# Depthwise convolution on TensorE: two left-over columns moved from the edge to the middle, and a last chunk stored by channel

## Chip, cores and metric

One core of one Trainium2 chip. The metric is device microseconds of one execution, given as the median of three runs of the kernel before: 1214.75 us (1213.81 to 1215.19).

## What is computed

x has 32 images of 384 channels of 56x56 fp32. It is normalised by groups (32 groups of 12 channels, mean and variance over a group's channels and pixels of one image), convolved channel by channel with the sum of five kernels, which all fit into 7x7, and added to x:

```python
def _L0_conv_ref(x, w77, b77, w53, b53, w35, b35, w7w, w7h, w5w, w5h):
    bias = (b77 + b53 + b35)[None, :, None, None]
    return (dwconv(x, w77, 3, 3) + dwconv(x, w53, 2, 1) + dwconv(x, w35, 1, 2)
            + dwconv(dwconv(x, w7w, 0, 3), w7h, 3, 0)
            + dwconv(dwconv(x, w5w, 0, 2), w5h, 2, 0) + bias)

# _gn: (g - mean) / sqrt(var + 1e-5) over 32 groups of channels
x = x + _L0_conv_ref(_gn(x), ...)
```

## The kernel before

**Tiling.** A channel of all images stands on 128 partitions: partition 4b + q holds quarter q of image b, 14 rows and 3 more above and below (IR = 20 rows of W = 56 pixels). TensorE multiplies over the partitions, so a channel is first transposed. Its 56 columns are cut into NT = 9 tiles of TW = 6 columns, 120 values each (20 rows by 6 columns), and REST = 2 columns that fill no tile. Tile t has the columns from W - (t+1)\*TW on, so tile 0 is at the right edge, tile 8 has columns 2 to 7, and the rest is columns 0 and 1.

**One channel on TensorE.** `transpose` (L801, L804) turns nine tiles of fp32 and one fp16 block of the rest (`zr`: the two columns as high part, high part again and low part, 3x40 = 120 values) into PSUM (`tps`). `convolve` then takes each transposed tile as weights, and a band of the channel's taps as the moving operand: a tile of 6 columns reaches OW = 12 columns of the output (3 more on each side), by 14 rows, so 168 moving columns for one matmul. There are three passes over the tiles: the high parts of data with the high and low parts of the taps (L832), and the low parts of the data (`xL`, L843) with the high parts of the taps. The output row is cut in two halves, each in a PSUM bank of its own (`cps`): half 0 gets tiles 0 to 3, half 1 gets tiles 4 to 8 and the rest (L836). A tile at the edge of the image doesn't need all 12 columns. The list `spans` says for each tile at which column of its half it begins and how many it writes:

```python
                reach = W - (t + 1) * TW - PAD

                col = reach - HALVES[h][0] + LEFT[h]
                spans[h].append((t, col, min(OW, PITCHES[h] - col)))
```

Tile 0 at the right edge writes 10 columns (128x14x10, 140 moving columns), all others 12. At the left edge tile 8 begins at column -1 of the image, for which half 1 has a spare column (LEFT = (0, 1)). The rest writes RW + 1 = 6 columns, 84 moving columns.

**The other engines, per channel.** ScalarE (ACT) normalises tiles 0 to 5 into `z` (L558), copies the transposed high parts to fp16 (`xT`, L565) and scales half 1 into `y` (L571). GpSimd (POOL) normalises tiles 6 to 8 (L463), once in four channels also the rest (L473 to L484), fixes the halo rows (L455) and adds `y` to x (L534). VectorE (DVE) makes the low parts `xL` (L688), adds half 0 to x (L695) and takes the statistics of later groups (`bns`, L660). The orders are written by hand in the `steps` functions. Channels are counted n = 12g + i; TensorE transposes channel n + 2 before it convolves channel n, waits with half 0 of n for `first_done` of n - 1 (DVE) and with half 1 for `y_ready` of n - 1 (ACT).

**Bands.** Taps are prepared on chip in the first 20 us, saved to DRAM (`taps_strip`, `rest_strip`, `bias_strip`; the function `save` on SyncE's queue, SP) and loaded as bands for four channels at a time. Each of the 96 loads of the rest's band (`rband`, L322) has 120 rows of 14 x 4 x 6 fp16 values. On SP's queue `save` stands ahead of the load of group 1's first chunk of x. DVE takes the statistics of that chunk before its first `low`.

**The end.** Results are stored in chunks of four channels, one transfer for each quarter of the images. The last chunk is stored in pieces:

```python
    LAST_PIECES = ((0, 2), (2, 3), (3, 4))
```

The first two channels go as four transfers, the third as four, the last as four, of which two on SP's queue and two on ScalarE's.

Of the kernel before, what the change touches and what calls it, by code (L numbers as in the profile page):

```python
# [5 lines left out]
def bass_groupnorm_dwconv_kernel(nc: bass.Bass, x, w77, b77, w53, b53, w35, b35, w7w, w7h, w5w, w5h, out):  # L6
    fp32 = mybir.dt.float32
    fp16 = mybir.dt.float16
# [5 lines left out]
    P = 128  # L14
# [20 lines left out]
    RW = REST + PAD  # L35
# [8 lines left out]
    OW = TW + 2 * PAD  # L44
    CHUNK = 4
# [3 lines left out]
    RLINE = CHUNK * (RW + 1)  # L49
# [31 lines left out]
    LAST_PIECES = ((0, 2), (2, 3), (3, 4))  # L81
# [22 lines left out]
    with ctx:  # L104
# [7 lines left out]
        with ExitStack() as early:  # L112
            def sb_early(name, shape, dt):
                return early.enter_context(nc.sbuf_tensor(name, shape, dt))

            k77 = sb_early("k77", [NB, CHUNK, TAPS, TAPS], fp32)
            k53 = sb_early("k53", [NB, CHUNK, 5, 3], fp32)
            k35 = sb_early("k35", [NB, CHUNK, 3, 5], fp32)
            k7w = sb_early("k7w", [NB, CHUNK, 7], fp32)
            k7h = sb_early("k7h", [NB, CHUNK, 7], fp32)  # L120
            k5w = sb_early("k5w", [NB, CHUNK, 5], fp32)
            k5h = sb_early("k5h", [NB, CHUNK, 5], fp32)
            bia = sb_early("bia", [NB, 3, CHUNK], fp32)
# [9 lines left out]
            rstrip = sb_early("rstrip", [NB, 3, REST, IR, CHUNK, RW + 1], fp16)  # L133
            bstrip = sb_early("bstrip", [NB, 2, ROWS, CHUNK, 2, OW], fp16)
        band = sb("band", [P, NCH, ROWS, CHUNK, 2, OW], fp16)
        rband = sb("rband", [P, NCH, ROWS, CHUNK, RW + 1], fp16)
# [116 lines left out]

        def x_tiles(slot, i, t0, t1):
            rows = xin[:, slot, i, :].rearrange("p (r w) -> p r w", w=W)[:, :, W - t1 * TW:W - t0 * TW]
            return rows.rearrange("p r (t c) -> p t r c", c=TW)
# [73 lines left out]

        @block.sync
        def _(sp):
# [44 lines left out]
            def steps(g):  # L377
                for k in range(NCH):
# [5 lines left out]
                    if last_group(g) and k == NCH - 1:  # L384
                        for i0, i1 in LAST_PIECES:
                            n = g * CG + k * CHUNK + i1 - 1
                            if n < LAST:
                                sp.wait_ge(sum_done, n + 1)
                                store(sp, g, k, i0, i1)
                            else:  # L390
                                sp.wait_ge(first_done, LAST + 2)
                                store(sp, g, k, i0, i1, range(Q // 2))
                        continue
# [12 lines left out]
            for k in range(NCH):  # L406
                more = len(LAST_PIECES) - 1 if k == NCH - 1 else 0
                sp.wait_ge(x_stored[k], (GROUPS + more) * (16 * Q))

        @block.gpsimd  # L410
        def _(pool):
# [10 lines left out]
            def zero_slot(j):  # L422
# [10 lines left out]
            nc.gpsimd.tensor_copy(xT[CONST_AT:P, :, 0:(NT - 1) * P],  # L433
                                  ones_at[CONST_AT:P, 0:1].unsqueeze(2).to_broadcast([P - CONST_AT, 3, (NT - 1) * P]))
            nc.gpsimd.tensor_copy(xT[CONST_AT:P, :, (NT - 1) * P:NT * P],
                                  ones_at[CONST_AT:P, 1:2].unsqueeze(2).to_broadcast([P - CONST_AT, 3, P])).then_inc(const_ready, 1)
# [6 lines left out]
            for part, kind in enumerate((0, 1, 0)):  # L443
                for w in range(REST):
                    taps = strip[:, IR - TAPS:, :, kind, OW - TAPS + PAD - w:]
                    filled = nc.gpsimd.tensor_copy(rstrip[:, part, w, IR - TAPS:, :, 1:1 + TAPS - PAD + w], taps)  # L446
# [19 lines left out]
            def rest_high(g, k):  # L466
# [5 lines left out]
                rows = xin[:, g % XRING, k * CHUNK:(k + 1) * CHUNK, :].rearrange("p i (r w) -> p i r w", w=W)[:, :, :, 0:REST]  # L472
# [76 lines left out]
        def _(act):  # L549
# [80 lines left out]
            store(act, GROUPS - 1, NCH - 1, *LAST_PIECES[-1], range(Q // 2, Q))  # L630
# [158 lines left out]
        def _(pe):  # L789
# [22 lines left out]
            for t in range(NT):  # L812
                h = 0 if t < NT_FIRST else 1
                reach = W - (t + 1) * TW - PAD

                col = reach - HALVES[h][0] + LEFT[h]
                spans[h].append((t, col, min(OW, PITCHES[h] - col)))

            def convolve(g, i, share):
# [4 lines left out]
                for h in range(2):  # L824
# [5 lines left out]
                    for part in range(2):  # L830
                        for t, col, cols in spans[h]:
                            nc.tensor.matmul(dst[:, :, col:col + cols], xT[0:KB, i % 3, t * P:(t + 1) * P],  # L832
                                             mats[part][:, :, 0:cols], start=(t, part) == (spans[h][0][0], 0), stop=False,
                                             skip_group_check=True)
                    if h == 1:
                        nc.tensor.matmul(dst[:, :, 0:RW + 1], xT[0:KR, i % 3, NT * P:(NT + 1) * P], rest, start=False, stop=False,  # L836
# [5 lines left out]
                    for t, col, cols in spans[h]:  # L842
                        last = nc.tensor.matmul(dst[:, :, col:col + cols], xL[0:KB, i % 3, t * P:(t + 1) * P],  # L843
                                                mats[0][:, :, 0:cols], start=False, stop=t == spans[h][-1][0],
# [62 lines left out]
```

## Time and profile before

| | |
|---|---|
| median of 3 runs | 1214.75 us (1213.81 to 1215.19) |
| the profiled execution's own time | 1217.68 us |
| its span, first to last instruction | 1215.57 us (shown as 1215.6) |
| PE busy | 1173.0 us, 96% |
| DVE busy | 1133.8 us, 93% |
| ACT, POOL busy | 1036.9 us (85%), 1043.0 us (86%) |
| DMA | 396.18 MB, mean 326 GB/s |
| mean granted TensorE clock | 0.997 |

Shares are of the span. A matmul's record is its whole passage (some 235 ns), while the next begins long before it ends: the pace of TensorE is read from starts, and the chain of waits lists such pieces, start to start. "x8" after a piece is the number of instructions in it.

### The profile page before, as it was taken

What the parts mean: (1) busy time and instruction counts of PE and PEld (TensorE: products, weight loads), DVE (VectorE), ACT (ScalarE), POOL (GpSimd) and SP (SyncE); (2) the same over time, 40 slices, a digit from 0 to 9 for tenths busy, and PEclk for the clock granted to TensorE, in tenths of its full rate; (3) what the DMA queues carried; (4) which work ended last, traced back from release to release, by engine and by line L of the source; (5) the groups of instructions that cost most, each with busy time, mean ns of one, the idle gap of its engine ahead of it and who ended that gap; (6) DMA issues with size and microseconds to landing.
All of it is one profiled execution on the core that took longest, in us unless ns stands there. A gap on an engine that the chain in (4) does not pass through costs nothing.

```text
span 1215.6 us, 37860 instructions
## 1 busy us (share of the span) xinstructions
PE 1173.0 (96%) x14676; PEld 1170.5 (96%) x14676; DVE 1133.8 (93%) x1724; ACT 1036.9 (85%) x1195; POOL 1043.0 (86%) x1463
## 2 busy tenths in 40 slices
PE   0799999999999999999999999999999999999997
PEld 0799999999999999999999999999999999999997
DVE  6799999999999999999999999999999999999965
ACT  2688888888888888888888888888888888888886
POOL 5688888888888888888988888988888988888985
PEclk9999999999999999999999999999999999999999
DMA  9999999999999999899999999999999999999544
GB/s 303 337 350 330 344 334 343 333 342 348 329 343 336 346 331 345 328 348 332 343 333 340 333 348 329 348 328 347 335 341 336 340 339 338 338 336 343 197 184 160
DMA packets 139493, 396.18 MB, mean 326 GB/s; under 512 B 19402, under 2 KB 31147, under 8 KB 139316
## 3 DMA queue, kind: packets, MB, share of 16 engines
q1 hardware_dynamic: 138324, 393.41, 88.7%
q8 instruction: 117, 1.92, 0.6%
q10 hardware_dynamic: 992, 0.36, 0.1%
q14 instruction: 60, 0.49, 0.1%
HBM read 238.13 MB, written 155.58 MB: 324 GB/s over the span
## 4 chain that ended last, share of the span: by engine, by line
PE 92%; DVE 4%; DMA 1%; SPq 1%; ACT 0%; issue 0%; POOL 0%; DVEq 0%; ACTq 0%; POOLq 0%
PE cps L832 39%; PE tps L804 30%; PE cps L843 20%; DVE bns L660 2%; PE tps L801 2%; DMA xin<-in_x_dram 1%; PE cps L836 1%; DVE xL L688 1%; DVE xin L695 1%; PE cps L851 0%; SPq L339 0%; ACT xT L565 0%; POOL rstrip L446 0%; SPq L357 0%; ACT z L558 0%
## 5 line engine op out<-in xcount | busy, mean ns | idle before, releaser
L832 PE MATMUL cps<-band,xT 122*128 122x168 f16 (+1 forms) x6912 | 619.6, 234 | 5.2 <-DVE xin L695 1.7
L688 DVE TENSOR_TENSOR xL<-tps,xT 120x1152 f16<-120x1152 f32 x384 | 519.6, 1353 | 34.0 <-ACT xT L565 13.4
L534 POOL TENSOR_TENSOR xin<-xin,y 128x490 f32<-128x490 f32 x383 | 437.0, 1141 | 108.9 <-ACT y L571 101.3
L832 PEld LDWEIGHTS cps<-band,xT 122*128 122x128 f16 x6912 | 506.7, 97 | 6.8 <-issue 2.7
L565 ACT ACTIVATE xT<-tps 120x1280 f16<-120x1280 f32 x384 | 469.9, 1224 | 7.2 <-PE tps L801 7.2
L804 PE MATMUL tps<-ident,z 128*120 128x128 f32 x3456 | 441.2, 273 | 0.6 <-ACT z L558 0.6
L660 DVE BATCH_NORM_STATS2 bns<-xin 128x6 f32<-128x448 f32 x672 | 386.2, 613 | 11.5 <-DMA xin<-in_x_dram 11.5
L558 ACT ACTIVATE z<-xin,norm 128x720 f32<-128x720 f32 x384 | 377.1, 982 | 0.5 <-POOL xin L455 0.4
L804 PEld LDWEIGHTS tps<-ident,z 128*120 128x120 f32 x3456 | 375.3, 138 | 0.9 <-ACT z L558 0.9
L843 PE MATMUL cps<-band,xL 122*128 122x168 f16 (+1 forms) x3456 | 373.6, 234 | 2.5 <-DVE xL L688 2.5
L571 ACT ACTIVATE y<-cps,chan 128x490 f32<-128x490 f32 x383 | 256.9, 671 | 138.2 <-PE cps L843 138.2
L843 PEld LDWEIGHTS cps<-band,xL 122*128 122x128 f16 x3456 | 257.9, 98 | 2.7 <-DVE xL L688 2.7
L463 POOL TENSOR_SCALAR z<-xin,norm 128x360 f32<-128x360 f32 x384 | 246.9, 643 | 11.4 <-PE tps L801 5.2
L695 DVE SCALAR_TENSOR_TENSOR xin<-cps,chan,xin 128x378 f32<-128x378 f32 x384 | 229.0, 596 | 20.6 <-PE cps L843 20.5
L455 POOL TENSOR_SCALAR xin<-xin,inside,norm 128x672 f32<-128x672 f32 x191 | 172.2, 902 | 0.2
L801 PE MATMUL tps<-ident,zr 128*120 128x128 f16 x384 | 84.1, 219 | 0.0
L836 PE MATMUL cps<-rband,xT 120*128 120x84 f16 x384 | 80.4, 209 | 0.0
L473 POOL TENSOR_SCALAR zf<-xin,norm 128x160 f32<-128x160 f32 x96 | 60.7, 632 | 0.0
L478 POOL CAST zr<-zf 128x320 f16<-128x320 f32 x96 | 43.2, 450 | 13.2 <-POOL zf L473 0.8
L484 POOL TENSOR_TENSOR zr<-zf,zr 128x160 f16<-128x160 f32 x96 | 47.0, 490 | 8.2
L801 PEld LDWEIGHTS tps<-ident,zr 128*120 128x120 f16 x384 | 51.1, 133 | 0.1
L851 PE MATMUL cps<-spread,same 128*128 128x12 f32 x64 | 10.7, 240 | 28.2 <-DVE spread L668 28.2
(73 smaller groups left out, 200.3 us busy)
## 6 DMA issues: line engine op xcount, KB each, us to landing
out_dram<-xin SPq DMA_DIRECT2D x380, 392.0 KB, 4.0
xin<-in_x_dram SPq DMA_DIRECT2D x192, 560.0 KB, 6.2
xin<-in_x_dram SPq DMA_DIRECT2D x192, 476.0 KB, 7.0
band<-taps_strip SPq DMA_DIRECT2D x96, 252.0 KB
rband<-rest_strip SPq DMA_DIRECT2D x96, 78.8 KB
band<-taps_strip SPq DMA_DIRECT2D x186, 4.5 KB
band<-bias_strip SPq DMA_DIRECT2D x96, 5.2 KB
out_dram<-xin SPq DMA_DIRECT2D x4, 196.0 KB, 2.3
```

Source lines behind the costliest of these rows:

```text
L455: nc.gpsimd.tensor_scalar(rows, rows, inside[:, side:side + 1], norm[:, g % XRING, 2 + side:3 + side], ALU.mult, ALU.add).then_inc(pad_rea ...
L463: nc.gpsimd.tensor_scalar(z_tiles(n, NT_ACT, NT), x_tiles(g % XRING, i, NT_ACT, NT), norm[:, g % XRING, 0:1], norm[:, g % XRING, 1:2], ALU ...
L534: nc.gpsimd.tensor_tensor(xs, xs, y[:, i % 2, :].rearrange("p (r w) -> p r w", w=WIDTHS[1]), ALU.add).then_inc(sum_done, 1)
L558: nc.scalar.activation(z_tiles(n, 0, NT_ACT), x_tiles(g % XRING, i, 0, NT_ACT), ACT.Identity, bias=norm[:, g % XRING, 1:2], scale=norm[:, ...
L565: nc.scalar.activation(xT[0:KP, i % 3, :], tps[0:KP, i % 2, 0:(NT + 1) * P], ACT.Copy).then_inc(hi_ready, 1)
L571: nc.scalar.activation(y[:, i % 2, :].rearrange("p (r w) -> p r w", w=WIDTHS[1]), c_half(1), ACT.Identity, scale=chan[:, n:n + 1]).then_in ...
L660: return nc.vector.bn_stats(bns[:, s, :], xin[:, g % XRING, k * CHUNK:(k + 1) * CHUNK, at:at + STAT])
L688: nc.vector.tensor_tensor(xL[0:KP, i % 3, :], tps[0:KP, i % 2, 0:NT * P], xT[0:KP, i % 3, 0:NT * P], ALU.subtract).then_inc(lo_ready, 1)
L695: nc.vector.scalar_tensor_tensor(out=xs, in0=c_half(0), scalar=chan[:, n:n + 1], in1=xs, op0=ALU.mult, op1=ALU.add).then_inc(first_done, 1)
L804: nc.tensor.transpose(tps[0:KP, i % 2, t * P:(t + 1) * P], z[:, i % 2, t * KP:(t + 1) * KP], ident[:, :])
L832: nc.tensor.matmul(dst[:, :, col:col + cols], xT[0:KB, i % 3, t * P:(t + 1) * P], mats[part][:, :, 0:cols], start=(t, part) == (spans[h][0 ...
L843: last = nc.tensor.matmul(dst[:, :, col:col + cols], xL[0:KB, i % 3, t * P:(t + 1) * P], mats[0][:, :, 0:cols], start=False, stop=t == spa ...
```

## The change

It moves the two columns of the rest from columns 0 and 1 to columns 18 and 19, between tile 5 (the last of ScalarE's) and tile 6 (the first of GpSimd's). Tiles 6 to 8 move two columns to the left, so that tile 8 is at the left edge, has columns 0 to 5 and writes 10 columns. The rest is in the middle of its half and has columns on both sides: it writes 8. Its band, its strip in DRAM and its clearing grow from 6 to 8 columns. The last chunk is stored channel by channel, one transfer of all 128 partitions each, three on SP's queue and the last on ScalarE's.

```diff
-    RW = REST + PAD
+    RW = REST + 2 * PAD
@@
+    REST_AT = W - NT_ACT * TW - REST
-    RLINE = CHUNK * (RW + 1)
+    RLINE = CHUNK * RW
@@
-    LAST_PIECES = ((0, 2), (2, 3), (3, 4))
@@
-        rband = sb("rband", [P, NCH, ROWS, CHUNK, RW + 1], fp16)
+        rband = sb("rband", [P, NCH, ROWS, CHUNK, RW], fp16)
@@
+        def left(t):
+
+            return W - (t + 1) * TW - (REST if t >= NT_ACT else 0)
+
         def x_tiles(slot, i, t0, t1):
-            rows = xin[:, slot, i, :].rearrange("p (r w) -> p r w", w=W)[:, :, W - t1 * TW:W - t0 * TW]
+            rows = xin[:, slot, i, :].rearrange("p (r w) -> p r w", w=W)[:, :, left(t1 - 1):left(t0) + TW]
@@
+        def store_channel(eng, g, i):
+
+            dst = bass.AP(out.tensor, (g * CG + i) * H * W, [[C * H * W, B], [PIX, Q], [1, PIX]])
+            eng.dma_start(dst, xin[:, g % XRING, i, HALO:HALO + PIX]).then_inc(x_stored[i // CHUNK], 16)
@@
-                        for i0, i1 in LAST_PIECES:
-                            n = g * CG + k * CHUNK + i1 - 1
-                            if n < LAST:
-                                sp.wait_ge(sum_done, n + 1)
-                                store(sp, g, k, i0, i1)
-                            else:
-                                sp.wait_ge(first_done, LAST + 2)
-                                store(sp, g, k, i0, i1, range(Q // 2))
+                        for i in range(k * CHUNK, CG - 1):
+                            sp.wait_ge(sum_done, g * CG + i + 1)
+                            store_channel(sp, g, i)
@@
-            nc.gpsimd.tensor_copy(xT[CONST_AT:P, :, 0:(NT - 1) * P],
-                                  ones_at[CONST_AT:P, 0:1].unsqueeze(2).to_broadcast([P - CONST_AT, 3, (NT - 1) * P]))
-            nc.gpsimd.tensor_copy(xT[CONST_AT:P, :, (NT - 1) * P:NT * P],
-                                  ones_at[CONST_AT:P, 1:2].unsqueeze(2).to_broadcast([P - CONST_AT, 3, P])).then_inc(const_ready, 1)
+            for t0, t1, kind in ((0, NT_ACT - 1, 0), (NT_ACT, NT, 0), (NT_ACT - 1, NT_ACT, 1)):
+                filled = nc.gpsimd.tensor_copy(xT[CONST_AT:P, :, t0 * P:t1 * P],
+                                               ones_at[CONST_AT:P, kind:kind + 1].unsqueeze(2).to_broadcast([P - CONST_AT, 3, (t1 - t0) * P]))
+            filled.then_inc(const_ready, 1)
@@
-                    taps = strip[:, IR - TAPS:, :, kind, OW - TAPS + PAD - w:]
-                    filled = nc.gpsimd.tensor_copy(rstrip[:, part, w, IR - TAPS:, :, 1:1 + TAPS - PAD + w], taps)
+                    taps = strip[:, IR - TAPS:, :, kind, OW - TAPS:]
+                    filled = nc.gpsimd.tensor_copy(rstrip[:, part, w, IR - TAPS:, :, w:w + TAPS], taps)
@@
-                rows = xin[:, g % XRING, k * CHUNK:(k + 1) * CHUNK, :].rearrange("p i (r w) -> p i r w", w=W)[:, :, :, 0:REST]
+                rows = xin[:, g % XRING, k * CHUNK:(k + 1) * CHUNK, :].rearrange("p i (r w) -> p i r w", w=W)[:, :, :, REST_AT:REST_AT + REST]
@@
-            store(act, GROUPS - 1, NCH - 1, *LAST_PIECES[-1], range(Q // 2, Q))
+            store_channel(act, GROUPS - 1, CG - 1)
@@
-                spans[h].append((t, col, min(OW, PITCHES[h] - col)))
+                col = left(t) - PAD - HALVES[h][0] + LEFT[h]
+                off = max(0, -col)
+                spans[h].append((t, col + off, min(OW, PITCHES[h] - col) - off, off))
+            rest_col = REST_AT - PAD - HALVES[1][0] + LEFT[1]
@@
-                                             mats[part][:, :, 0:cols], start=(t, part) == (spans[h][0][0], 0), stop=False,
+                                             mats[part][:, :, off:off + cols], start=(t, part) == (spans[h][0][0], 0), stop=False,
@@
-                        nc.tensor.matmul(dst[:, :, 0:RW + 1], xT[0:KR, i % 3, NT * P:(NT + 1) * P], rest, start=False, stop=False,
+                        nc.tensor.matmul(dst[:, :, rest_col:rest_col + RW], xT[0:KR, i % 3, NT * P:(NT + 1) * P], rest, start=False, stop=False,
```

On TensorE, one channel in the order of the program, from the last pass of its half 0 to the next transposes; the sizes are output partitions x rows x columns. Before:

```order
L843 MATMUL cps<-band,xL 128x14x10
L843 MATMUL cps<-band,xL 128x14x12 x3
L832 MATMUL cps<-band,xT 128x14x12 x10
L836 MATMUL cps<-rband,xT 128x14x6
L843 MATMUL cps<-band,xL 128x14x12 x5
L804 MATMUL tps<-ident,z 120x128 x9
L801 MATMUL tps<-ident,zr 120x128
```

And with the change (its lines are 5 or 6 further down):

```order
L849 MATMUL cps<-band,xL 128x14x10
L849 MATMUL cps<-band,xL 128x14x12 x3
L838 MATMUL cps<-band,xT 128x14x12 x4
L838 MATMUL cps<-band,xT 128x14x10
L838 MATMUL cps<-band,xT 128x14x12 x4
L838 MATMUL cps<-band,xT 128x14x10
L842 MATMUL cps<-rband,xT 128x14x8
L849 MATMUL cps<-band,xL 128x14x12 x4
L849 MATMUL cps<-band,xL 128x14x10
L809 MATMUL tps<-ident,z 120x128 x9
```

Half 0 is as it was. In half 1 three matmuls go from 12 to 10 columns of 14 rows, and the rest's from 6 to 8. The second of the narrow ones now stands ahead of the rest's matmul, and the third ahead of the fp32 transposes.

On SP's queue, the last transfers of the program. Before:

```order
L317 DMA band<-bias_strip 2x1344
L322 DMA rband<-rest_strip 120x336
L329 DMA out_dram<-xin 32x4x784 x12
L329 DMA out_dram<-xin 32x2x784 x4
L329 DMA out_dram<-xin 32x784 x6
```

With the change:

```order
L321 DMA band<-bias_strip 2x1344
L326 DMA rband<-rest_strip 120x448
L333 DMA out_dram<-xin 32x4x784 x12
L338 DMA out_dram<-xin 32x4x784 x3
```

Ten transfers of the last chunk become three, and on ScalarE's queue two become one. Each load of `rband` takes rows of 448 values in place of 336.

## Rows read from the trace of the kernel before

**Rows 1.** The page: engines' busy time, DMA in all.

```profile
PE 1173.0 (96%) x14676; PEld 1170.5 (96%) x14676; DVE 1133.8 (93%) x1724; ACT 1036.9 (85%) x1195; POOL 1043.0 (86%) x1463
...
DMA packets 139493, 396.18 MB, mean 326 GB/s; under 512 B 19402, under 2 KB 31147, under 8 KB 139316
```

**Rows 2.** Busy time by stretch: PE, PEld, DVE, ACT, POOL; then PEclk, DMA share, GB/s.

```profile
55.00:60.00 5.00, 4.81 (x62) 4.64 (x60) 5.00 (x9) 3.11 (x5) 3.34 (x5) 1.00 1.03 418
...
100.00:1100.00 1000.00, 1000.00 (x12590) 1000.00 (x12588) 965.47 (x1455) 884.80 (x1019) 883.21 (x1239) 1.00 0.93 339
```

**Rows 3.** Who waited for whom, 100 to 1210 us: total us, times, longest.

```profile
DVE xin L695 <- PE cps L843: 19.8, 46, 1.5
DVE xL L688 <- ACT xT L565: 9.6, 44, 0.2
```

**Rows 4.** Chain of waits, one channel in mid-run: start us, us, what.

```profile
603.04 0.56 PE cps L832 x8
603.60 0.28 PE cps L843 x4
603.88 0.72 PE cps L832 x10
604.61 0.04 PE cps L836
...
605.01 0.98 PE tps L804 x9
```

**Rows 5.** Chain of waits from 100 to 1100 us, shares by line.

```profile
by line: PE cps L832 42.4%; PE tps L804 32.5%; PE cps L843 21.3%; PE tps L801 1.8%; PE cps L836 1.5%; PE cps L851 0.4%
```

**Rows 6.** The rest's matmul, 100 to 1100 us: count and duration.

```profile
L836 PE MATMUL cps<-rband,xT x330: 202/215/217, 101.2 to 1098.8; 120*128 120x84 f16 x165
```

**Rows 7.** Groups by shape, weight loads (PEld): busy us, mean ns, idle before.

```profile
L832 PEld LDWEIGHTS cps<-band,xT 122*128 122x128 f16 x6912 | 506.7, 97 | 6.8 <-issue 2.7 <-ACT xT L565 1.9 <-DMA rband<-rest_strip 1.8
...
L804 PEld LDWEIGHTS tps<-ident,z 128*120 128x120 f32 x3456 | 375.3, 138 | 0.9 <-ACT z L558 0.9
```

**Rows 8.** VectorE's timeline, 603 to 613.5 us: start, duration.

```profile
603.66 0.72 DVE L665 BATCH_NORM_AGGREGATE triple<-bns 128x2 f32<-128x126 f32 x1
...
604.84 0.60 DVE L695 SCALAR_TENSOR_TENSOR xin<-cps,chan,xin 128x378 f32<-128x378 f32 x1
```

**Rows 9.** Chain of waits, 604 to 609.2 us: the next half 0.

```profile
606.05 0.56 PE cps L832 x8
```

**Rows 10.** Chain of waits, 80 to 99 us.

```profile
95.74 0.61 DVE xin L695
...
96.48 0.72 PE cps L832 x8
```

**Rows 11.** Chain of waits at the start, 19 to 41 us.

```profile
19.19 1.47 POOL rstrip L446 x6
...
25.59 10.42 DMA xin<-in_x_dram
...
36.14 3.79 DVE bns L660 x7
```

**Rows 12.** DMA issues: count, KB each, median us from issue to landing.

```profile
out_dram<-xin SPq DMA_DIRECT2D x380, 392.0 KB, 4.0
...
rband<-rest_strip SPq DMA_DIRECT2D x96, 78.8 KB
...
out_dram<-xin SPq DMA_DIRECT2D x4, 196.0 KB, 2.3
out_dram<-xin SPq DMA_DIRECT2D x6, 98.0 KB, 2.0
rest_strip<-rstrip SPq DMA_DIRECT2D x1, 540.0 KB
```

**Rows 13.** Chain of waits at the end: the last piece.

```profile
1209.48 0.73 DVE xin L701
```

**Rows 14.** Timeline of SP's queue from 1209.9 us: start, us, count.

```profile
1209.88 3.79 SPq L329 DMA_DIRECT2D out_dram<-xin  x6
```

More of the change, by code:

```diff
@@ L132, in bass_groupnorm_dwconv_kernel @@
             strip = sb_early("strip", [NB, IR, CHUNK, 2, OW], fp16)
-            rstrip = sb_early("rstrip", [NB, 3, REST, IR, CHUNK, RW + 1], fp16)
+            rstrip = sb_early("rstrip", [NB, 3, REST, IR, CHUNK, RW], fp16)
             bstrip = sb_early("bstrip", [NB, 2, ROWS, CHUNK, 2, OW], fp16)
         band = sb("band", [P, NCH, ROWS, CHUNK, 2, OW], fp16)
-        rband = sb("rband", [P, NCH, ROWS, CHUNK, RW + 1], fp16)
+        rband = sb("rband", [P, NCH, ROWS, CHUNK, RW], fp16)
         y = sb("y", [P, 2, ROWS * WIDTHS[1]], fp32)
@@ L406, in _ @@
             for k in range(NCH):
-                more = len(LAST_PIECES) - 1 if k == NCH - 1 else 0
-                sp.wait_ge(x_stored[k], (GROUPS + more) * (16 * Q))
+                last = CHUNK if k == NCH - 1 else Q
+                sp.wait_ge(x_stored[k], ((GROUPS - 1) * Q + last) * 16)
         @block.gpsimd
@@ L813, in _ @@
                 h = 0 if t < NT_FIRST else 1
-                reach = W - (t + 1) * TW - PAD
-                col = reach - HALVES[h][0] + LEFT[h]
-                spans[h].append((t, col, min(OW, PITCHES[h] - col)))
+                col = left(t) - PAD - HALVES[h][0] + LEFT[h]
+                off = max(0, -col)
+                spans[h].append((t, col + off, min(OW, PITCHES[h] - col) - off, off))
+            rest_col = REST_AT - PAD - HALVES[1][0] + LEFT[1]
             def convolve(g, i, share):
@@ L830, in convolve @@
                     for part in range(2):
-                        for t, col, cols in spans[h]:
+                        for t, col, cols, off in spans[h]:
                             nc.tensor.matmul(dst[:, :, col:col + cols], xT[0:KB, i % 3, t * P:(t + 1) * P],
-                                             mats[part][:, :, 0:cols], start=(t, part) == (spans[h][0][0], 0), stop=False,
+                                             mats[part][:, :, off:off + cols], start=(t, part) == (spans[h][0][0], 0), stop=False,
                                              skip_group_check=True)
                     if h == 1:
-                        nc.tensor.matmul(dst[:, :, 0:RW + 1], xT[0:KR, i % 3, NT * P:(NT + 1) * P], rest, start=False, stop=False,
+                        nc.tensor.matmul(dst[:, :, rest_col:rest_col + RW], xT[0:KR, i % 3, NT * P:(NT + 1) * P], rest, start=False, stop=False,
                                          skip_group_check=True)
@@ L841, in convolve @@
                     pe.wait_ge(lo_ready, n + 1)
-                    for t, col, cols in spans[h]:
+                    for t, col, cols, off in spans[h]:
                         last = nc.tensor.matmul(dst[:, :, col:col + cols], xL[0:KB, i % 3, t * P:(t + 1) * P],
-                                                mats[0][:, :, 0:cols], start=False, stop=t == spans[h][-1][0],
+                                                mats[0][:, :, off:off + cols], start=False, stop=t == spans[h][-1][0],
                                                 skip_group_check=True)
```

## The prediction

> **What bounds the kernel now.** I read the page first: PE is busy for 1173.0 us, 96% of the span, VectorE for 93%, the others for 85 or 86% [rows 1]. Shares alone don't name a bound, so next the busy time by stretch: from 100 to 1100 us PE has 1000.00 of 1000 us, at a granted clock of 1.00 (the 2.4 GHz level), and VectorE 965.47 [rows 2]. Then the waits: in that part nobody is listed as having kept PE waiting, and no one waits for a DMA; VectorE waits for PE (19.8 us) and for ScalarE (9.6 us) [rows 3]. The chain of waits says the same for one channel: piece after piece is PE's, each beginning where the last one ended [rows 4], and over the 1000 us its shares are PE's alone [rows 5]. So in the long middle the kernel is as fast as TensorE's stream of matmuls. There are 330 rest matmuls in it [rows 6], one a channel, so a channel takes 1000/330 = 3.03 us.
>
> This isn't so at the start. Until 95.74 us the chain is mostly VectorE's, and at 96.48 us it goes over to TensorE with channel 16 and stays there [rows 10] until VectorE's last addition at 1209.48 us [rows 13]. What TensorE gains counts only in channels 16 to 383, that is 368 times.
>
> **The change in the matmuls.** Three matmuls a channel go from 168 to 140 moving columns, and one from 84 to 112; in all 3 x 28 - 28 = 56 columns fewer. I price them by pieces of the chain, not by columns.
>
> - A matmul of 168 columns: ten in 0.72 us, 72 ns each [rows 4].
> - One of 140: half 0 has twelve matmuls in 0.56 + 0.28 = 0.84 us, of which three are narrow ones already. With 72 to 73 ns for the nine wide ones, 0.183 to 0.192 us is left for three: 63 ns [rows 4]. So a narrowed matmul gives 9.5 ns, a little less than its 28 columns at the wide one's pace (72/168 x 28 = 12 ns).
> - The rest's, 84 columns: 1.5% of 1000 us over 330, 45 ns [rows 5, 6]. The fp16 block's transpose has 128 columns and takes 1.8%, 55 ns [rows 5]. At 112 columns I take the value between them, 45 + 28/44 x 10 = 51 ns: **+6 ns**. Bounds: 0 (something other than columns holds the short one at 45 ns) and +12 (28 columns at the wide one's pace).
> - Two of the narrowed ones are followed by a matmul whose weights are fp16, like those in half 0: **-9.5 ns each, -19**. The third stands ahead of the transposes, whose weights are fp32; a load of such weights is recorded with 138 ns, one of the others with 97 [rows 7]. It has now 63 ns to hide behind in place of 72. No row shows that pair, so it gives between 0 and 9.5 ns; I take **-5**.
>
> Together -19 - 5 + 6 = -18 ns a channel, and 368 x 18 ns = **-6.6 us**. The bounds: -28.5 and nothing for the rest gives -10.5 us; -19, 0 and +12 gives -2.6 us.
>
> Here the Trainium skill speaks against the change: TensorE: Matmul & The Clock Gate, section Back-to-back issue gap, states that in a stream in which each matmul has its weight load, the spacing is set by both, some 81 ns at 128 columns and 131 ns at 512. The trace disagrees, with 72 ns at 168 columns and a load for each. If the slope of that rule held, an estimate from that page is 28 x 50/384 = 3.6 ns a step, -2.7 us in all where I have -6.6.
>
> **Who must keep up.** VectorE is nearest to becoming late. After the aggregate (0.72 us) its addition of half 0 ends at 604.84 + 0.60 = 605.44 us [rows 8], and TensorE's next half 0, which waits for it, begins at 606.05 us [rows 9]: 0.6 us to spare at the tightest place I found. The lag builds up over a few channels, so 18 ns each take less than 0.1 us of it. VectorE's 965.47 us in 1000 leave 3.5%, the change asks for 0.018/3.03 = 0.6%. ScalarE and GpSimd have 88% in that stretch. Their work isn't changed: the same 18 columns for GpSimd's three tiles and the same two for the rest, from other places. I cost this at nothing.
>
> **DMA.** The rest's band grows by a third: 78.8 KB to 105 KB, 96 times [rows 12], 2.6 MB on 396.18 [rows 1], or 0.65%. It moves at 339 GB/s from 100 to 1100 us, while 55 to 60 us shows 418 [rows 2], and nobody waits for a landing [rows 3]. SP's order is as before. Nothing on the path; if this cover went, see the second rival.
>
> **The start.** GpSimd's six copies into the rest's strip (1.47 us) are in the chain [rows 11]. They go from 112 or 140 elements to 196; from their 0.25 us each I take +0.05 to +0.1 each, some +0.4 us until SP may go on. The strip's save is 540 KB [rows 12] and becomes 720; it stands ahead of the load that ends at 36.01 us and that VectorE waits for [rows 11]. At 339 GB/s the 180 KB more take 0.5 us. The delays overlap in part, as the queues are full of x then: **+0.7 us**, between 0 and +1.2. The larger clearing and the third copy of constants lie ahead of GpSimd's wait for the strip.
>
> **The end.** VectorE ends at 1209.48 + 0.73 = 1210.21 us [rows 13]. SP issues six transfers from 1209.88 to 1213.67 us, one in 0.63 us [rows 14], the last two being the last channel's; one of 98 KB lands 2.0 us after its issue [rows 12], so about 1215.1 us. It is the queue that is late, not the bytes. After the change the last channel is one transfer, issued on ScalarE's queue at about 1210.24. For 392 KB the list has 4.0 us, but with loads beside it; from 98 to 196 KB landing grows by 0.3 us, which gives 2.9 us for 392 [rows 12]. That is 1213.1; the third channel's transfer, issued some 0.8 us earlier, is still under way, so 1213.3: **-1.8 us**, between -2.8 (2.0 us, as the small ones) and -0.8 (4.0 us), and 0 if both crowd each other.
>
> **The sum.** -6.6 + 0.7 - 1.8 = -7.7 us. The profiled execution has a span of 1215.57 us and a time of its own of 1217.68 us; they become 1207.9 and 1210.0. The three runs' median is 1214.75, 2.9 us below the profiled one's time, and the difference carries over: **1207.0 us**, 0.6% less. Bounds added up: 1214.75 - 10.5 - 2.8 = 1201.5 and 1214.75 - 2.6 + 1.2 = 1213.4. That all ends meet is unlikely; the forecast's own range is 1203.5 to 1210.5.
>
> **Rivals.**
>
> 1. *Something other than columns paces half 1 (chance 7%).* Each matmul has a weight load, and the rest's, of 84 columns, takes 45 ns where its share of the wide one's 72 would be 36 [rows 4, 5]. If a narrow matmul in front of the rest or of an fp32 load gives nothing back, the 18 ns are lost. What is left is +0.7 - 1.8: 1213.6 us, no difference to be measured. Against it: the three narrow ones of half 0 are faster in the same stream. This is what the rule of the Trainium skill named above would come near to.
> 2. *The DMA engines become the bound (3%).* Place: the loads of x in the middle. Price: the DMA share there is 0.93 [rows 2]; if that is in truth full, the time follows the bytes, which grow by 0.65% and another 180 KB: +8 us, less 1.8 at the end, and TensorE's gain is void: 1221 us, **slower**. It decides once a chunk lands later than VectorE wants it, which shows as waits of `bns` for `xin`. Against it: no such wait after 100 us [rows 3], and 418 GB/s in an early stretch [rows 2].
> 3. *VectorE takes over in part (5%).* Its lag after the aggregate eats the 0.6 us [rows 8, 9], and TensorE waits once a group. If half of the gain went this way, it would be 1214.75 - 3.3 - 1.1 = 1210.4 us.
> 4. *The gain is the full 9.5 ns thrice and the rest costs less (in my forecast's range):* -28.5 + 3 ns by 368 is -9.4 us, 1204.3.
>
> **The chances.** 85% for the forecast in its range, 7, 3 and 5% for the three rivals. A measurement of this kernel tells a difference from about 0.2%, 2.4 us. Faster by more: the forecast and the third rival, 0.9 less a little for a bad end of the bounds, 0.89. Within: the first rival and that end, 0.08. Slower: 0.03. For the range, 1203.5 to 1211.0 leaves out the first two rivals and a tenth for sizes beyond the ends.
>
> **What would show it.** Right: the chain's ten matmuls of half 1 go from 0.72 to 0.70 us (two narrow ones), L842 stands with some 51 ns in place of 45, and the starts of half 0 are 3.01 us apart in place of 3.03, with PE again at 1000 of 1000 us. At the start, the load's landing at 36.4 to 36.9 us. At the end, 3.1 us from VectorE's last addition to the last landing in place of 4.9. Wrong: waits of PE for VectorE or ScalarE in the middle, of `bns` for `xin` after 100 us, matmuls of 10 columns at 70 ns in half 1, or a transfer of a channel that lands after 4 us.

## The result

The changed kernel takes 1203.82 us (median of 4 runs, 1202.77 to 1204.61), the kernel before 1214.97 us beside it; the ratio is 0.9905, with a 95% interval of 0.989 to 0.9921. That is 11.5 us less by the ratio, where 7.7 us less (1207.0 us) was forecast: the direction was right, the size half as large again, and 0.9905 of the 1214.75 us of the prediction's median is 1203.2 us, 0.3 us below the range's low end of 1203.5 (the median itself lies 0.3 us above it). A second timing of the same kernel gave 0.9914 (0.9899 to 0.9929), 1203.89 us.

The page of the changed kernel, engines and DMA, against [rows 1]:

```profile
span 1202.8 us, 37853 instructions
PE 1161.1 (97%) x14676; PEld 1158.5 (96%) x14676; DVE 1132.9 (94%) x1724; ACT 1036.9 (86%) x1195; POOL 1044.3 (87%) x1464
...
DMA packets 139365, 398.95 MB, mean 332 GB/s; under 512 B 19274, under 2 KB 31019, under 8 KB 139188
```

PE is busy for 11.9 us less, the others as long as before. Its long middle, in busy time by stretch (columns as in [rows 2]):

```profile
100.00:1100.00 1000.00, 1000.00 (x12712) 1000.00 (x12709) 973.85 (x1468) 893.34 (x1029) 891.72 (x1250) 1.00 0.94 344
```

TensorE is the bound as before, at the same clock, and does 12712 matmuls in the 1000 us where it did 12590. The chain of waits of one channel in mid-run, against [rows 4]:

```profile
604.12 0.56 PE cps L838 x8
604.68 0.28 PE cps L849 x4
604.96 0.70 PE cps L838 x10
605.66 0.05 PE cps L842
605.71 0.35 PE cps L849 x5
```

Half 0 is the same, 0.84 us. In half 1 the ten take 0.70 us in place of 0.72, and the five 0.35 in place of 0.36. To get a channel's time closer than by such pieces, I read the first and the last start of the rest's matmul between 100 and 1100 us; the profile gives them with the count. Here the row of the changed kernel:

```profile
L842 PE MATMUL cps<-rband,xT x333: 213/213/214, 100.9 to 1097.9; 120*128 120x112 f16 x167
```

(1097.9 - 100.9)/332 = 3.003 us a channel, and by [rows 6] (1098.8 - 101.2)/329 = 3.032 before: 29 ns less, where -18 was forecast. The chain goes over to TensorE in channel 16, at 96.24 us against 96.48 [rows 10], and its end is, against [rows 13]:

```profile
1198.61 0.73 DVE xin L706
```

So the stretch bound by TensorE took 1209.48 - 96.48 = 1113.00 us before and 1198.61 - 96.24 = 1102.37 now: **-10.6 us**. After VectorE's last addition the span goes on for 1215.57 - 1210.21 = 5.36 us before, and for 1202.77 - 1199.34 = 3.43 now: **-1.9 us**. Up to channel 16 it is -0.2 us. That makes -12.8 us for the two profiled executions; the two timings say -10.4 to -11.5 (by ratios and by medians), and what lies between is the subject of the third and fourth experiments.

### The profile page after: what moved, and what is told of

Its sections match the earlier page's. It is cut to its first block, busy times and chain, and to the rows that moved or that the text cites. A ratio compares the mean times of both kernels' runs of the same rounds, so it can differ in the third digit from the quotient of the medians.

```text
span 1202.8 us, 37853 instructions
## 1 busy us (share of the span) xinstructions
PE 1161.1 (97%) x14676; PEld 1158.5 (96%) x14676; DVE 1132.9 (94%) x1724; ACT 1036.9 (86%) x1195; POOL 1044.3 (87%) x1464
## 4 chain that ended last, share of the span: by engine, by line
PE 92%; DVE 3%; DMA 2%; SPq 1%; issue 0%; ACT 0%; POOL 0%; ACTq 0%; POOLq 0%
PE cps L838 39%; PE tps L809 30%; PE cps L849 20%; DMA xin<-in_x_dram 2%; PE tps L806 2%; PE cps L842 2%; DVE bns L665 1%; DVE xL L693 1%; SPq L348 1%; DMA bias_strip<-bstrip 0%; PE cps L857 0%; DVE xin L700 0%; SPq L305 0%; ACT xT L570 0%; POOL rstrip L451 0%
## 5 line engine op out<-in xcount | busy, mean ns | idle before, releaser
L838 PE MATMUL cps<-band,xT 122*128 122x168 f16 (+1 forms) x6912 | 610.5, 233 | 6.5 <-DVE xin L700 3.5
L693 DVE TENSOR_TENSOR xL<-tps,xT 120x1152 f16<-120x1152 f32 x384 | 519.5, 1353 | 25.9 <-ACT xT L570 11.9
L809 PEld LDWEIGHTS tps<-ident,z 128*120 128x120 f32 x3456 | 371.4, 138 | 1.5 <-ACT z L563 1.5
L849 PE MATMUL cps<-band,xL 122*128 122x168 f16 (+1 forms) x3456 | 367.3, 232 | 1.2 <-DVE xL L693 1.2
L842 PE MATMUL cps<-rband,xT 120*128 120x112 f16 x384 | 81.9, 213 | 0.0
```

The source lines that it names most:

```text
L693: nc.vector.tensor_tensor(xL[0:KP, i % 3, :], tps[0:KP, i % 2, 0:NT * P], xT[0:KP, i % 3, 0:NT * P], ALU.subtract).then_inc(lo_ready, 1)
L809: nc.tensor.transpose(tps[0:KP, i % 2, t * P:(t + 1) * P], z[:, i % 2, t * KP:(t + 1) * KP], ident[:, :])
```

## The experiments

The theory after the result: every narrowed matmul gives back nearly all of its columns, wherever it stands; the end is worth what the queues show; and the rest's wider band costs something at the start that one profile doesn't show. The rival was my own set of prices, with the difference made up elsewhere.

**1 and 2. The two parts of the change by themselves.** `e1_tiles_only` has the tiles, the rest and its band as changed, and stores the last chunk as before; `e2_store_only` is the kernel before with the new stores.

```diff
 e1_tiles_only, from the changed kernel
-                        for i in range(k * CHUNK, CG - 1):
-                            sp.wait_ge(sum_done, g * CG + i + 1)
-                            store_channel(sp, g, i)
+                        for i0, i1 in LAST_PIECES:
...
-            store_channel(act, GROUPS - 1, CG - 1)
+            store(act, GROUPS - 1, NCH - 1, *LAST_PIECES[-1], range(Q // 2, Q))
 e2_store_only, from the kernel before: the same the other way round
```

> The tiles and the rest as in the changed kernel, the last chunk stored in pieces as before. Theory (columns set the pace of every matmul of half 1, the one ahead of the fp32 transposes too): the whole gain of the middle, 368 x 28.9 ns = 10.6 us, is here, and nothing of the end: 1214.97 - 10.6 = about 1204.5 us, 9.0 to 11.5 us less than before, and from VectorE's last addition to the end of the span 5.4 us as before. Rival (my prediction's prices, -18 ns a channel, and the rest of the gain from elsewhere): 6.6 us less, 1208.4 us.

> The kernel before with the last chunk stored one transfer a channel. Theory: 1.9 us less than before (the end takes 3.4 us after VectorE's last addition in place of 5.4), 1213.1 us, and the middle at 3.03 us a channel. Rival (the stores matter for more than the end): over 3 us less.

`e1_tiles_only`: 1207.32 us, ratio 0.9931 (0.9918 to 0.9943), 8.4 us less. In its trace the middle is the changed kernel's to the nanosecond, 3.003 us a channel, and the end takes 5.46 us as before. `e2_store_only`: 1212.91 us, ratio 0.9984 (0.9975 to 0.9993), 1.9 us less, with 3.032 us in the middle and 3.41 us at the end. So the two parts are apart, the end is worth its 1.9 us, and the tiles give some 8 us (by the interval 6.9 to 10.0). They should give 10.6, though: in the timed runs 2.2 us are missing from `e1_tiles_only` (0.6 to 3.7), and its chain goes over to TensorE only at 97.53 us.

**3. The wide band without its columns.**

```diff
 from the kernel before
-    RLINE = CHUNK * (RW + 1)
+    RLINE = CHUNK * (RW + 3)
...
-                rest = rband[0:KR, i // CHUNK, :, i % CHUNK, :]
+                rest = rband[0:KR, i // CHUNK, :, i % CHUNK, 0:RW + 1]
```

> The kernel before with the rest's strip and band 8 columns wide in DRAM and SBUF, the last two filled with zeros and not read: the matmul still takes 6. So it has the transfers and the clearing of the change without its columns. Theory (the start isn't set by that strip's bytes, its DMA is covered): within 0.5 us of before. Rival (my prediction): 0.5 to 1.2 us slower, all of it before 100 us. Second rival (the DMA engines bind): 8 us slower.

The timed result is no difference: 1214.74 us beside 1214.72, ratio 0.9997 (0.9988 to 1.0007). The trace says that this is two things that cancel. The rest's matmul in it, 6 columns as in [rows 6]:

```profile
L836 PE MATMUL cps<-rband,xT x331: 202/202/203, 100.2 to 1098.4; 120*128 120x84 f16 x166
```

A channel takes (1098.4 - 100.2)/330 = 3.025 us, 7 ns less than before, which no theory had expected. The three numbers after the count are the shortest, median and longest record: 202, 202 and 203 ns here, but 202, 215 and 217 before [rows 6]. So before there were two kinds of this matmul. The kernel before shows them in its chain, four channels in a row, from the rest's matmul to the transposes:

```profile
595.55 0.04 PE cps L836
595.59 0.37 PE cps L843 x5
595.95 0.98 PE tps L804 x9
...
598.56 0.06 PE cps L836
598.61 0.36 PE cps L843 x5
598.98 0.98 PE tps L804 x9
...
601.58 0.05 PE cps L836
601.64 0.36 PE cps L843 x5
602.00 0.98 PE tps L804 x9
```

The stretches are 0.40, 0.42, 0.42 us here, and 0.40 in the fourth [rows 4]. Sorted by the channel's place in its chunk over the middle of the trace, places 0 and 3 take 116 ns from the rest's start to that of the second matmul after it, places 1 and 2 130 ns; with the wide strip all four take 116. A row of 6 fp16 values has 12 bytes, and in the kernel before the rows of the four channels stand at 0, 12, 24 and 36 bytes of a line of 48: those of places 1 and 2 cross a multiple of 16 bytes, the others don't. At a pitch of 8 values none crosses. The Trainium skill (SBUF — State Buffer, section Door 1: The DMA port swizzle) speaks of 16-byte lines in SBUF, each crossing of which pays a penalty. The trace agrees, with 14 ns for a matmul of 14 rows; that it is this crossing and not another effect of the pitch was not tried by itself. It isn't the start of the row alone: place 3 starts at byte 36, no better aligned than place 1 at byte 12, and is as fast as place 0.

So the middle of this kernel gives 368 x 7.2 ns = 2.6 us, and the timed runs show a gain of 0.4 us, by the interval between a gain of 1.5 and a loss of 0.9: some 2 us, between 1 and 3.5, are lost again. The middle is the same in every channel of a trace, which leaves the start.

**4. Bytes at the start.** `e5_extra_save` saves the rest's strip of 540 KB a second time, to a place that nobody reads.

```diff
 from the kernel before, behind the save of rest_strip
+                sp.dma_start(bass.AP(spare_strip.tensor, 0, [[RRECORD, NB], [1, RRECORD]]),
+                              rstrip[:, :, :, :, :, :]).then_inc(rest_saved, 16)
```

> The kernel before with the rest's strip saved twice: 540 KB more written to a spare place in DRAM in the first 30 us, nothing else. Theory (up to about 96 us the DMA engines and VectorE set the pace together, and bytes put ahead of x's loads cost time): 540 KB at 339 GB/s, 1.6 us slower, all before 100 us. By the same theory the change's 180 KB and three larger first bands cost 0.8 us. Rival (the start has slack for them, and its differences are chance): within 0.5 us of before.

The edit does a little more than add bytes: SP's queue now waits for this save too (`rest_saved` from 32 to 48) before it issues the first bands and the loads of x behind them.

1217.61 us, ratio 1.0022 (1.0014 to 1.0031): 2.7 us slower, 1.7 to 3.8. Its middle is 3.032 us a channel and its end 5.35 us, as before, so the start pays. Shared out over its bytes that is 5 us a MB, more than the 2.9 us a MB of 339 GB/s, but the longer wait is in it. For the change's 180 KB and its three larger first bands (79 KB) the same price is 1.3 us. Its profile alone doesn't show it: half 0 of channel 16 begins at 95.71 us, sooner than in the profile of the kernel before.

That is a matter of the draw. The profiled execution of the kernel before took 1217.68 us, 2.7 more than its median, and as a channel of the middle takes the same to the nanosecond in all traces with the same matmuls (before and `e2_store_only`; the changed kernel, its second run and `e1_tiles_only`), the excess is likely to lie in the start. The table takes each profile's excess over its kernel's median off the moment at which half 0 of channel 16 begins:

| kernel | strip saved at the start | profile | excess | corrected |
|---|---|---|---|---|
| before | 540 KB | 96.5 | 2.7 | 93.8 |
| e2_store_only | 540 KB | 94.0 | 0.1 | 93.9 |
| e5_extra_save | 2 x 540 KB | 95.7 | -0.7 | 96.4 |
| e3_wide_strip | 720 KB | 95.5 | -0.7 | 96.1 |
| e1_tiles_only | 720 KB | 97.5 | 0.9 | 96.7 |
| changed, its second run | 720 KB | 96.2, 96.2 | 0.8, 0.7 | 95.4, 95.5 |
| e7_split_end | 720 KB | 95.3 | -0.4 | 95.7 |
| e4_nine, e9_rest_six | 720 KB | 94.6, 94.6 | -0.2, 0.1 | 94.8, 94.6 |
| e10_two_parts | 480 KB | 94.8 | 0.7 | 94.1 |

In the profile of `e10_two_parts` the end was 0.7 us longer than in that of the changed kernel (4.13 against 3.43 us), with the same stores. That is in its excess: without it the row stands at 94.8, among the kernels with the wide strip.

Sorted this way the kernels with the old strip stand at 93.8 and 93.9 us, those with the wide one at 94.6 to 96.7, 95.5 in the mean, and the doubled save at 96.4. The correction is argued, not shown, and the spread of 2 us within one kind of start bounds what it can tell; but with the two timed results (experiments 3 and 4) it suggests that the wide strip costs 1 to 2.5 us at the start.

What a microsecond of the start goes to has a part that none of the experiments separates: TensorE's clock. In every profile it falls for some microseconds of the first 70. The row of 40 to 45 us (the third number from the end is the granted clock), first of the kernel before, then of `e1_tiles_only`:

```profile
40.00:45.00 5.00, 3.76 (x27) 3.77 (x28) 2.96 (x3) 0.00 (x0) 0.44 (x1) 0.66 1.06 269
```

```profile
40.00:45.00 5.00, 3.12 (x24) 2.79 (x23) 3.97 (x5) 0.00 (x0) 0.64 (x1) 0.50 1.05 298
```

At 0.50 the clock is at its 1.2 GHz level, and the matmuls take longer. In the chain of waits of the kernel before nine transposes take 1.29 us there, where they take 0.98 in mid-run [rows 4]:

```profile
44.12 1.29 PE tps L804 x9
```

From 35 to 40 us, before it fell, TensorE had been busy for 2.13 of 5.00 us. Over the first 70 us the clock is at the lower level for 3.4 us in the first profiles of both kernels (in the changed one between 60 and 70 us, at 0.83 in the mean), and for 6.8 us in `e1_tiles_only` and in the changed kernel's second run. The timed executions have a mean granted clock each. In those of one kernel a lower one goes with a longer time: the kernel before took 1214.3 us in the mean of eight at 0.999 and 1215.9 in that of five at 0.997, some 0.8 us for each 0.001. The mean clock was 0.9968 with the wide strip (11 executions) and 0.9963 with the doubled save (12), against 0.9981 (21) and 0.9977 (17) for the kernel before timed beside them. By the same price that is an estimate of 1.0 to 1.1 us in either case (the mean clock counts the idle end of a run too), two fifths to a half of what each start lost (2.7 and some 2 us). So the cost of the bytes is likely to be in part that of a longer stretch at the lower clock, and 5 us a MB can't be read as a rate of the queues. Whether the bytes bring that stretch about isn't shown.

**5. Fewer bytes at the start.** `e10_two_parts` saves the strip without its third part, a copy of the first, and loads those rows from the first.

```diff
 from the changed kernel
-    RRECORD = 3 * REST * IR * RLINE
+    RRECORD = 2 * REST * IR * RLINE
...
+            for p0, p1 in ((0, 2 * RP), (2 * RP, 3 * RP)):
+                dst = rband[p0:p1, k, :, :, :].rearrange("p r c w -> p (r c w)")
```

> The changed kernel with the rest's strip saved in two parts in place of three (the third is a copy of the first, and its rows of the band are loaded from the first by a sixth transfer): 240 KB fewer written at the start, two copies fewer on GpSimd, one transfer more in each of 96 band loads. Theory (bytes and steps ahead of x's loads cost time at the start, 2.4 to 2.7 us for 540 KB): 1.0 to 1.3 us less than the changed kernel, all before 100 us, and 3.003 us a channel in the middle. Rival (the three more issues on SP's queue at the start cost as much as the bytes give): within 0.5 us of the changed kernel.

> The changed kernel once more, beside the two others of this call, to compare with on the same chip. Theory: a ratio of 0.990 to 0.992 to before and 3.003 us a channel in the middle; its stretch up to channel 16 may differ from the first profile's by up to 2 us, since the profiles so far have it between 94.0 and 97.5 us. Rival: none, it is a reference.

1203.11 us, ratio 0.9904 (0.9888 to 0.9921), beside 1203.89 us and 0.9914 (0.9899 to 0.9929) for the changed kernel. The difference of 0.8 to 1.2 us has the expected sign, but the intervals overlap: not shown. In its profile the end took 4.13 us in place of 3.43, which may hide a part.

**6. The order at the start.** `e8_saves_later` puts the load of group 1's first chunk ahead of the saves.

```diff
 from the changed kernel
-    SAVES_AT = NCH
-    BANDS_AT = {NCH + 1: 0, NCH + 2: 1, NCH + 3: 2}
+    SAVES_AT = NCH + 1
+    BANDS_AT = {NCH + 2: 0, NCH + 3: 1, NCH + 4: 2}
```

> The changed kernel with the loads of x one chunk earlier against the saves of the strips and the first bands: group 1's first chunk is issued on SP's queue ahead of the saves, and the bands one chunk later. Theory (VectorE waits at the start for that chunk, until 34.6 us): VectorE has it before 27 us, its first low part comes at 31 to 33 us in place of 38.3, and as the bands come at about 38 to 40 the first half 0 stays near 38 us; VectorE's lead then shortens the stretch up to channel 16 by 2 to 5 us. Rival (the start is bound by bytes, in whatever order): within 1 us of the changed kernel, or slower as the bands come late.

1206.88 us, ratio 0.9929 (0.9916 to 0.9942): 2 to 3 us slower than the changed kernel. The expectation's guard was wrong, the bands didn't stay at 38 to 40 us. TensorE's wait in the waits from 30 to 100 us, and the piece of the chain:

```profile
PE cps L838 <- DMA rband<-rest_strip: 6.9, 1, 6.9
```

```profile
35.54 7.45 DMA rband<-rest_strip
```

The first half 0 starts at 43.04 us in place of 37.77. In the changed kernel the same wait was:

```profile
PE cps L838 <- DMA rband<-rest_strip: 1.3, 1, 1.3
```

The clock has a share here too. It is at 0.50 from 40 to 45 us and at 0.65 from 45 to 50, and the eight matmuls of the first half 0 take 1.25 us, where they take 0.56 in mid-run:

```profile
43.04 1.25 PE cps L838 x8
```

x moved ahead puts the bands behind. The start is a balance of two kinds of transfer: in this order TensorE waits for the bands, in the other VectorE waits for x.

**7. Fewer columns for the rest.** `e9_rest_six` leaves two of the rest's eight columns out of the output.

```diff
 from the changed kernel
-  dst[:, :, rest_col:rest_col + RW], ..., rest, ...
+  dst[:, :, rest_col:rest_col + RW - 2], ..., rest[:, :, 0:RW - 2], ...
```

> The changed kernel with the rest's matmul taking the first 6 of its 8 columns (the outer two columns' taps of the rest are missing from the output); band, rows and transfers stay as they are. The kernel before had 6 columns too, in rows of 12 bytes at a pitch of 12. Theory (columns pace the rest's matmul too, and what it gave back elsewhere was the better row pitch, worth 7 ns a channel in the kernel before with a wide strip): 28 columns fewer are 11.7 ns, 2.991 us a channel against 3.003, 4.3 us less than the changed kernel. Rival (the 8 columns cost only the 4 ns that the two traces differ by): 2.999 us a channel, 1.5 us less.

```profile
L842 PE MATMUL cps<-rband,xT x334: 201/202/203, 102.3 to 1098.8; 120*128 120x84 f16 x167
```

(1098.8 - 102.3)/333 = 2.992 us a channel, 11 ns less than the changed kernel, and 1199.06 us, 4.8 us less. The rest's eight columns do cost their 28 moving columns, 11 ns (28/2.4 is 11.7).

**8. Narrower still at the edges.** The tenth column of the edge tiles is read by nobody, so `e4_nine` writes nine.

```diff
 from the changed kernel
-                off = max(0, -col)
-                spans[h].append((t, col + off, min(OW, PITCHES[h] - col) - off, off))
+                off = max(0, LEFT[h] - col)
+                spans[h].append((t, col + off, min(OW, LEFT[h] + WIDTHS[h] - col) - off, off))
```

> The changed kernel with the matmuls of the two edge tiles 9 columns wide in place of 10: the tenth is the spare column that nobody reads. Six matmuls a channel go from 140 to 126 moving columns, the left ones then start at an odd column. Theory (columns pace): 14 columns at 2.4 a ns are 5.8 ns, six of them 35 ns a channel, 368 times 12.9 us less than the changed kernel: about 1191 us, if VectorE keeps up. Rival (a narrow matmul is already held up by its weight load or by the odd start): little less or slower than the changed kernel, 1203 us or more.

1204.2 us, ratio 0.9908 (0.9893 to 0.9923), the changed kernel's time. A channel takes 3.006 us:

```profile
L842 PE MATMUL cps<-rband,xT x332: 213/213/214, 102.3 to 1097.3; 120*128 120x112 f16 x166
```

Matmuls of 14 rows of 9 follow one another at 61.8 ns, those of 10 at 61.7. The theory of columns fails here: nine columns cost as much as ten. On the left the rows also begin at an odd value, on the right they don't, and both sides show it, so it isn't the start of the row. Whether it is the odd row of the moving operand or that of the output isn't shown.

**9. Which engine is next.** `e6_light_half` takes eleven more matmuls of half 1 down to ten columns and leaves the rest's out.

```diff
 from the changed kernel
+                            if h == 1 and (t, part) != (NT_FIRST, 0):
+                                cols = min(cols, OW - 2)
...
-                    if h == 1:
+                    if h == 1 and n == 0:
```

> The changed kernel, in which eleven more matmuls of half 1 write 10 columns and the rest's matmul is left out (but for one channel): the outer columns of tiles 4 to 7 and the two columns' share of the convolution are missing from the output. It asks which engine comes next. TensorE alone would need 11 x 10.5 + 54 = 170 ns a channel less, 2.83 us. Theory: VectorE binds first, at 2.84 to 2.93 us a channel, with waits of TensorE for VectorE in the middle and PE busy below 100%; 26 to 60 us less than the changed kernel. Rival (ScalarE, GpSimd or the DMA engines bind first): 2.95 us a channel or more, and waits of another kind.

1139.84 us, 64 us less than the changed kernel. Both expectations of what binds were wrong. Its middle:

```profile
100.00:1100.00 1000.00, 1000.00 (x13142) 1000.00 (x13140) 991.69 (x1548) 948.54 (x1092) 942.08 (x1329) 1.00 0.99 358
```

TensorE is still busy for all of it, and in the waits nobody keeps it waiting; VectorE waits for it 3.5 us:

```profile
DVE xin L700 <- PE cps L853: 3.5, 6, 0.6
```

A channel takes 2.828 us, 175 ns less, by the starts of half 0. VectorE's busy share of 99% and the DMA share of 0.99 say that little is left, but the change's 29 ns were never near that.

**10. The end once more.** `e7_split_end` cuts the last transfer in two halves of partitions, for two queues.

```diff
 from the changed kernel
+                        sp.wait_ge(first_done, LAST + 2)
+                        store_channel(sp, g, CG - 1, 0, B // 2)
...
-            store_channel(act, GROUPS - 1, CG - 1)
+            store_channel(act, GROUPS - 1, CG - 1, B // 2, B)
```

> The changed kernel with its very last transfer cut in two halves of the partitions, one on SP's queue, one on ScalarE's. Theory (what is left of the end is mostly a transfer's fixed time): 0.3 us less at the end, not to be seen in the timed runs. Rival (the queue's descriptors limit it): over 0.8 us less.

Neither: 1204.76 us, ratio 0.9916 (0.9898 to 0.9934), and in the trace the end takes 4.09 us in place of 3.43. Half of the channel on SP's queue is issued right behind the third channel's transfer:

```profile
1197.66 1.39 SPq L338 DMA_DIRECT2D out_dram<-xin  x2
1197.72 0.73 DVE L708 SCALAR_TENSOR_TENSOR xin<-cps,chan,xin 128x490 f32<-128x490 f32 x1 [0.60 <-PE cps L851]
1198.48 0.65 ACTq L338 DMA_DIRECT2D out_dram<-xin  x1
```

As the end took 4.13 us in experiment 5 too, whose last stores are the changed kernel's, this may be chance as well as the cut. Neither the trace nor the timed runs show a gain, so nothing speaks for the rival's 0.8 us; one profile doesn't rule it out.

## Why the prediction was wrong in size

- **What bounds.** Right: TensorE alone from channel 16 on, PE at 1000 of 1000 us, 368 channels. The rival in which VectorE takes over fell with experiment 9, and that of the DMA engines with no wait for x in the middle and with 358 GB/s in experiment 9, where the changed kernel has 344.
- **The step that failed is the price of the narrowed matmuls: -19 - 5 = -24 ns a channel forecast, -33 measured.** The starts in the trace of the changed kernel, averaged over the middle, give 11.7 ns for the first (61.7 in place of 72.5, and the next one 0.9 sooner), 10.0 for the second and 10.9 for the third, the first transpose's 0.6 ns included: 32.6 ns of the 35 that three times 28 columns make at 2.4 a ns. Two things were off. The third, ahead of the fp32 transposes, gave its full share, which makes 5.9 of the 8.6 ns: I had halved it, since the record of an fp32 weight load is 138 ns against 97. Such a record says how long a load is under way, not how long the next matmul must wait: the transposes, each with such a load, follow one another at 108 to 112 ns. And the 63 ns of a narrow matmul was a mean over the three of half 0, of which one comes right behind the transposes and takes 66 ns; the other two take 61.7 and 62.6. The mean was right and the place was wrong.
- **The rest: +6 forecast, +3 to +4 measured** (3 by the starts of it and of the three matmuls behind it, 4 by what is left of the channel's 29), near by luck, since two errors cancel. Its columns cost +11 (experiment 7), which is near the bound of +12, and -7 came from the pitch of 8 values (experiment 3). Interpolating between 84 and 128 columns mixed a matmul with crossing rows into the line. Together -33 + 4 = -29 ns, 368 x 28.9 ns = -10.6 us, against -6.6 and even a little beyond my best bound of -10.5. The fourth rival, all three at full price and a cheaper rest (1204.3 us), was the nearest.
- **The rule that was weighed.** The slope of the stream rule in TensorE: Matmul & The Clock Gate (Trainium skill, section Back-to-back issue gap) would have given -2.7 us, an estimate from that page's figures; the first rival stands near it. The trace disagrees with it: 10.6 us, and each narrow matmul down by 10 to 12 ns. The same section's gap of a matmul without its weight load, columns by 2.4 plus 2.5 ns, gives 60.8 and 72.5 ns for 140 and 168 columns. The trace has 61.7 to 62.5 and 72.5 with a load for each.
- **The start: +0.7 forecast,** +1.3 to +2.4 by the timed runs of the changed kernel, with some 2 us of uncertainty. They say -10.4 to -11.5 us, against -10.6 for the middle and -2.2 for the end. (The end counts 0.3 more there than in the spans, since a run's own time is 2.1 us longer than its span with the old stores and 1.8 with the new.) The tiles alone miss 2.2 us, the wide strip 2 or so. The sign was right, the size was probably too small: I priced the bytes alone at 339 GB/s and put TensorE's clock at nothing. GpSimd's copies were right, 1.81 us in place of 1.47. The two profiles hid all this (-0.2 us), since that of the kernel before was a long draw. The landing of group 1's first chunk, forecast at 36.4 to 36.9 us, came at 34.61 in the first profile and at 35.34 in the second, sooner than before. VectorE did wait for it, 2.8 and 3.9 us, but in the first profile it waited 1.3 us more for a later chunk at 53.5 us, and there the chain of waits runs through that one. So the place is not settled.
- **The end: -1.8 forecast, -1.9 measured** in the spans, and 1.9 (0.9 to 3.0) in the timed runs of `e2_store_only`. The single transfer landed 2.9 us after its issue, as the line through the shorter ones had it.

```profile
out_dram<-xin ACTq DMA_DIRECT2D x1, 392.0 KB, 2.9
```

- **The marks set beforehand.** Ten matmuls in 0.70 us: yes. L842 with 51 ns: 52. Starts 3.01 us apart: 3.00. From VectorE's last addition to the last landing 3.1 us: the last wait ends 2.95 us after it. The landing of the first chunk: no. The range's upper end stands as 1210.5 in one place and 1211.0 in another, which matters for neither reading.

## What to carry to other kernels

In a stretch where one engine is busy all the time and waits for nobody, count what its instructions really do: moving columns here, saved in each of three passes, came back nearly in full (32.6 of 35 ns), in each of the 368 channels that TensorE bounds. Take the price of an edit from start-to-start times of the same shape in the same surroundings, not from durations of records or a mean over places. And when a layout changes with a size, check the alignment of its rows: half of the old rest's matmuls paid 14 ns for theirs, and a timed comparison alone would have called the wide strip worthless, as its start ate what its middle gave. And look at the granted clock of the start before its bytes are blamed. Set a profile's own time beside the median of the runs before a few microseconds of its start are compared with another's.

## What the runs showed of the hardware

- A matmul of 14 rows of 6 fp16 values takes 14 ns more, with the one behind it, when its 12-byte rows cross a multiple of 16 bytes (116 against 130 ns; shown by place in the chunk, gone at a pitch of 16 bytes; that the crossing is the cause fits all four places, but was not tried by itself).
- Rows of 9 values take as long as rows of 10 (61.8 and 61.7 ns), while 8 take 52.4 (in the rest's matmul) and 12 take 72.5.
- An fp32 weight load behind a matmul of 62 ns delays nothing that it doesn't also delay behind one of 72 ns (the first transpose takes 111.9 and 112.5 ns).
- 540 KB more written during the first 30 us, with the wait for them, cost 2.7 us (1.7 to 3.8), which 540 KB at 339 GB/s (1.6 us) don't explain.
- The granted clock falls to its 1.2 GHz level for 3.4 to 10.2 us at the start of a profile, and executions of one kernel are some 0.8 us longer for each 0.001 of a lower mean clock.
